# Tile 0 of x loaded first, and TensorE's side work split over each projection output

## The chip, the cores and the metric

One Trainium2 chip, all 8 of its cores. Each core computes one batch entry of 2048 rows by itself, and nothing is exchanged. The metric is the device time of the slowest core in microseconds (us). A trace is one profiled execution of the slowest core, here core 5.

## The reference, cut to what matters

```python
def attn(x):                    # x: (8, 2048, 2048), here already layer-normed
    q, kv = heads(x @ W_q.T), heads(x @ W_kv.T)      # 16 heads of 128
    qf, kvf = normalize(fft(q)), normalize(fft(kv))  # z / sqrt(sum |z|^2)
    qv = qf * cumsum(kvf, axis=1)                    # over the rows
    return ifft(qv).real @ W_o.T
def ffn(x):
    h = square(relu(x @ ternary(W_fc).T))            # hidden 8192
    return rms_norm(h) @ ternary(W_proj).T
x = x + layernorm(attn(layernorm(x)))
x = x + layernorm(ffn(layernorm(x)))
```

## The kernel before

Each engine has its own program, written out by hand, and executes it strictly in its order; semaphores tie the engines together. Stages follow each other: attention's projections with the running sum (0 to 603 us), W_o with the first residual (to about 870), the FFN's first matrix (to about 1770), its second (to the end). The change touches the first stage alone.

**Projection outputs.** The Fourier transform is folded into the weights, two heads (a pair p, 0 to 7) at a time, so that TensorE's product is the spectrum. A step is one pair p and one group g of 512 rows; `STEPS` lists 32 of them in order, `LAST` the last step of each pair. A step has four outputs tt = 0..3 (two of K, two of Q), each one PSUM bank of 128x512 made by 16 matmuls (L434). Output number z = 4*step + tt runs from 0 to 127. Below, "output z" is that. z = -1 stands for what lies ahead of output 0.

**Side work of TensorE.** Three kinds of jobs, made by `aux_jobs` and done by `aux`: ("w", c, j), four 128x128 matmuls (L393) that fold a quarter of the weights of chunk c (four chunks per pair: two of `wkv`, two of `wq`); ("t", t, half), eight 128x128 transposes (L384) that turn half of the normalized rows tile t (128 rows) into `x1T`; ("o", u, j), two matmuls of 128x512 on 64 columns of the array (L398) that fold W_o. All jobs share a ring of three banks, 5 to 7, in the order of the list `FILLS`: job a waits until job a-3 has been copied out. "t" jobs are copied out by ACT (L869, 1024 wide); "w" jobs of chunks 0 and 1 by ACT (L876), later ones by ACT for j = 0, 2 and by DVE for j = 1, 3 (L580); "o" jobs by DVE and ACT in turn. Before, all jobs of output z stand behind its 16 matmuls, on all engines. `TURN[t]` is the output at which tile t is turned; a group g needs its four tiles, so a step's first output waits for that copy.

**Making a tile.** x tile t is loaded by SP (five buffers, tile 4 only after raw weight chunk 3 has landed, tile t >= 5 after tile t-5 is normalized; raw chunks are loaded by POOL with a cast, four buffers, each after the chunk four before it is folded). DVE takes its statistics in `stats_x` at output TURN[t]-2 (L548 to L557), ahead of everything else of that output; ACT scales it in `x1_make` at output TURN[t]-1 (L844 to L858), also first. Tiles 0 to 3 are special: ACT only makes the reciprocal root (`x1_root`, L844, L848), and DVE scales (`x1_first`, L564).

**The rest of a step.** ACT: for K outputs a square and a copy (L918, L921), for Q outputs a copy (L925), the root of the previous step's q at tt = 1 (`q_root`, L896, L900) and of k at tt = 2 (`k_root`, L887, L891). DVE: `k_sum` (L589) and `product` of the previous step (L619 to L630) at tt = 1, `k_scan` (L595 to L603) and `q_sum` (L609, L611) at tt = 3. TensorE adds one matmul at tt = 1 (L407) and one at tt = 2 (L412).

Of the kernel before, what the change touches and what calls it, by code (L numbers as in the profile page):

```python
# [18 lines left out]
NT = 16  # L19
# [5 lines left out]
DMA = 16  # L25
KB = 256


STEPS = [(0, 0), (1, 0), (0, 1), (1, 1), (0, 2), (0, 3), (1, 2), (1, 3)] + [
    (p, g) for p in range(2, 8) for g in range(NG)]  # L30
NS = len(STEPS)
LAST = {p: max(s for s, (q, _) in enumerate(STEPS) if q == p) for p in range(8)}


TURN = [-1, -1, -1, -1, 5, 6, 7, 7, 9, 11, 13, 15, 16, 17, 18, 19]


def aux_jobs():


    jobs = {z: [] for z in range(-1, 4 * NS)}

    def chunk(z, c):
        jobs[z] += [("w", c, j) for j in range(4)]

    def turn(z, t):
        jobs[z] += [("t", t, 0), ("t", t, 1)]

    turn(-1, 0)
    chunk(-1, 0)  # L50
    turn(-1, 1)
    chunk(-1, 1)
    turn(-1, 2)
    turn(-1, 3)
    for z, c in ((0, 2), (0, 3), (1, 4), (2, 5), (3, 6), (4, 7)):
        chunk(z, c)
    for t in range(4, NT):
        turn(TURN[t], t)
    for z, c in ((24, 8), (26, 9), (28, 10), (30, 11)):
        chunk(z, c)  # L60
    for p in range(2, 7):
        for j in range(4):
            s = 8 + 4 * (p - 2) + j
            for tt in range(4):
                jobs[4 * s + tt].append(("w", 4 * (p + 1) + j, tt))
                if p < 6:
                    jobs[4 * s + tt].append(("o", 4 * (p - 2) + j, tt))
    return jobs


JOBS = aux_jobs()
FILLS = [job for z in range(-1, 4 * NS) for job in JOBS[z]]
FILL_NO = {job: a for a, job in enumerate(FILLS)}


# [100 lines left out]
def build_nc():  # L176
# [9 lines left out]
    cblk = nc.dram_tensor("cblk", [P, P + 8], F32, kind="ExternalInput").ap()  # L186
# [8 lines left out]
    with es:  # L195
# [171 lines left out]
        def tensor_program(pe):  # L367
# [55 lines left out]
            for s, (p, g) in enumerate(STEPS):  # L423
                for tt in range(4):
                    if tt == 0:
                        a = FILL_NO[("t", 4 * g + 3, 1)]
                        pe.wait_ge(s_auxA, evac_count(a, True))
                        folded(4 * p + 1)
                    if tt == 2:
                        folded(4 * p + 3)  # L430
                    if s:
                        pe.wait_ge(s_evp, 4 * (s - 1) + tt + 1)
                    for k in range(16):
                        h = pe.matmul(bank(tt), wf[p % 2][:, k, tt * P:(tt + 1) * P], x1T[:, g, k, :],  # L434
                                      start=(k == 0), stop=(k == 15))
                    h.then_inc(s_mm, 1)
                    if tt == 1 and s:
                        norm_q(s - 1)
                    if tt == 2:
                        norm_k(s)  # L440
                    for job in JOBS[4 * s + tt]:
                        aux(job)
# [101 lines left out]
        def vector_program(ve):  # L544
            def stats_x(t):
                ve.wait_ge(s_x[t % NX], DMA * (t // NX + 1))
                for i in range(4):
                    ve.bn_stats(st_x[:, 6 * i:6 * i + 6], xin[t % NX][:, i * T:(i + 1) * T]).then_inc(s_bn, 1)  # L548
                ve.wait_ge(s_bn, 4 * (t + 1))
                if 2 <= t < 6:  # L550
                    ve.wait_ge(s_srs, t - 1)
                    ve.wait_ge(s_x1, t - 1)
                elif t >= 6:
                    ve.wait_ge(s_snm, t - 5)
                ve.bn_aggr(mv_x[t % 2], st_x).then_inc(s_mv, 1)
                ve.wait_ge(s_mv, t + 1)
                ve.tensor_scalar(nm_x[t % 2], mv_x[t % 2][:, 0:1], -1.0, None, op0=ALU.mult).then_inc(s_st, 1)  # L557

            def x1_first(t):

                ve.wait_ge(s_srs, t + 1)
                if t >= 2:
                    ve.wait_ge(s_aux, FILL_NO[("t", t - 2, 1)] + 1)
                ve.tensor_scalar(x1b[t % 2], xin[t % NX], mv_x[t % 2][:, 0:1], rs_x[t % 2],  # L564
                                 op0=ALU.subtract, op1=ALU.mult).then_inc(s_x1, 1)
# [69 lines left out]
            for t in range(4):  # L635
                stats_x(t)
                if t:
                    x1_first(t - 1)
            x1_first(3)
            for s in range(NS):  # L640
                for tt in range(4):
                    z = 4 * s + tt
                    for t in range(4, NT):
                        if TURN[t] - 2 == z:
                            stats_x(t)
                    if tt == 1:
                        k_sum(s)
                    for job in JOBS[z]:
                        aux_evac(job)
                    if tt == 1 and s:  # L650
                        product(s - 1)
                    if tt == 3:
                        k_scan(s)
                        q_sum(s)
# [184 lines left out]
        def scalar_program(se):  # L839
            def x1_root(t):  # L840
                se.wait_ge(s_mv, t + 1)
                if t:
                    se.wait_ge(s_srs, t)
                se.activation(ln_x, mv_x[t % 2][:, 1:2], AF.Ln, bias=eps_ln).then_inc(s_sln, 1)  # L844
                se.wait_ge(s_sln, t + 1)
                if 2 <= t < 6:
                    se.wait_ge(s_x1, t - 1)
                se.activation(rs_x[t % 2], ln_x, AF.Exp, scale=-0.5).then_inc(s_srs, 1)  # L848
# [11 lines left out]
            def aux_evac(job):  # L860
                if not on_act(job):
                    return
                kind, c, j = job
                a = FILL_NO[job]
                b = 5 + a % 3
                se.wait_ge(s_aux, a + 1)
                if kind == "t":
                    g, tl = divmod(c, 4)
                    se.copy(x1T[:, g, 8 * j:8 * j + 8, tl * P:(tl + 1) * P], turn_view(b, j)).then_inc(s_auxA, 1)  # L869
                elif kind == "w":  # L870
                    p, i = divmod(c, 4)
                    if j == 0 and p >= 2:
                        se.wait_ge(s_mm, 4 * (LAST[p - 2] + 1))
                    dst = wf[p % 2][:, 4 * j:4 * j + 4, :].rearrange("p k (m r h e) -> p k m r h e", m=2, r=2, h=2)
                    src = bank(b).rearrange("p (k r e) -> p k r e", k=4, r=2)
                    se.copy(dst[:, :, i // 2, :, i % 2, :], src).then_inc(s_auxA, 1)  # L876
                else:
                    o = 4 * c + j
                    if o >= 4:
                        se.wait_ge(s_ost[o % 4], DMA * (o // 4))  # L880
                    se.copy(ost[o % 4], bank(b)).then_inc(s_auxA, 1)
# [19 lines left out]

            se.wait_ge(s_const, 2 * DMA)
            x1_root(0)
            for job in JOBS[-1]:
                if job[0] == "t" and job[2] == 0 and job[1] < 3:
                    x1_root(job[1] + 1)
                aux_evac(job)
            for s in range(NS):
                for tt in range(4):
                    z = 4 * s + tt  # L910
                    for t in range(4, NT):
                        if TURN[t] - 1 == z:
                            x1_make(t)
                    se.wait_ge(s_mm, z + 1)
                    if tt < 2:
                        if s:
                            se.wait_ge(s_nk, s)
                        se.activation(sqk[:, tt, :], bank(tt), AF.Square).then_inc(s_sqk, 1)  # L918
                        if s >= 2:
                            se.wait_ge(s_scan, 2 * (s - 1))  # L920
                        se.copy(Kt[s % 2][:, tt, :], bank(tt)).then_inc(s_evp, 1)  # L921
                    else:
                        if s >= 2:
                            se.wait_ge(s_pt, 3 * (s - 1))
                        se.copy(Qt[s % 2][:, tt - 2, :], bank(tt)).then_inc(s_evp, 1)  # L925
                    if tt == 1 and s:
                        q_root(s - 1)
                    if tt == 2:
                        k_root(s)
                    for job in JOBS[z]:  # L930
                        aux_evac(job)
# [130 lines left out]
        def sync_program(sp):  # L1062
            def x_load(t):
# [3 lines left out]
                    sp.wait_ge(s_x1, t - NX + 1)  # L1067
                sp.dma_start(out=xin[t % NX], in_=x_in[t * P:(t + 1) * P, :]).then_inc(s_x[t % NX], DMA)

            sp.dma_start(out=tmat[:, :], in_=cmat[:, :]).then_inc(s_const, DMA)  # L1070
            sp.dma_start(out=tblk[:, :], in_=cblk[:, :]).then_inc(s_const, DMA)
            for t in range(NT):
                x_load(t)
            for u in range(16):
                p, half = divmod(u, 2)
# [132 lines left out]
```

## Time and profile before

| | us |
|---|---|
| median of 3 runs | 2724.26 (2721.4 to 2725.64) |
| the profiled execution | 2725.68 |
| its span on core 5 | 2724.1 |
| spans of the 8 cores | 2706.8 to 2724.1 |
| PE busy | 2596.1 (95%) |
| DVE busy | 1907.0 (70%) |
| ACT busy | 1186.8 (44%) |

The span is the time from the first to the last instruction of the core; 1.6 us of the execution lie around it. Busy shares are means over four stages with different limits. In the first stage, from 220 us on, PE is busy without a gap; ahead of that it isn't.

### The profile page before, as it was taken

Reading aid. Unit: us, or ns where it says so; the run is one execution under the profiler, and the core shown is the slowest. Engines: PE = TensorE matmul, PEld = TensorE weight load, DVE = VectorE, ACT = ScalarE, POOL = GpSimd, SP = SyncE. Lnnn points to the kernel's source line nnn. Section 1 sums busy time; section 2 is a strip of 40 time slices with the busy share of each in tenths; the row PEclk is TensorE's granted clock in tenths of the full one; section 3 lists DMA queues with packets and bytes.
Section 4 is the critical chain, followed back from the end, with each engine's and each line's share of the span. In section 5 each row is a group of like instructions: output and inputs, shape, how many; then the busy total and the mean of one; then the engine's idle time right before and its main releaser. Section 6 shows DMA issues by size and latency. Waiting matters only on the chain.

```text
span 2724.1 us, 37274 instructions; the slowest of 8 cores (2706.8 to 2724.1 us)
## 1 busy us (share of the span) xinstructions
PE 2596.1 (95%) x12736; PEld 1215.4 (45%) x12736; DVE 1907.0 (70%) x2177; ACT 1186.8 (44%) x1309; POOL 97.3 (4%) x180
## 2 busy tenths in 40 slices
PE   5789999999989999999999999999999999997988
PEld 3344444444444444444444444444444444443433
DVE  4756666665666777777777777689998988993323
ACT  4754444433445444444444544444454444450000
POOL 0000000000000000000000000000000000000000
PEclk9999999999989999999999999999999999998999
DMA  9314444144432344444544444567677677668996
GB/s 223 121 17 79 94 97 94 27 155 147 140 124 101 70 93 79 92 79 80 98 78 91 80 84 88 100 185 223 192 195 211 195 217 210 200 182 289 307 330 240
DMA packets 133799, 388.48 MB, mean 143 GB/s; under 512 B 7792, under 2 KB 81904, under 8 KB 114672
## 3 DMA queue, kind: packets, MB, share of 16 engines
q1 hardware_dynamic: 106224, 293.82, 33.5%
q0 software_dynamic: 27392, 92.29, 20.5%
q8 instruction: 107, 1.75, 0.3%
q14 instruction: 76, 0.62, 0.1%
HBM read 390.27 MB, written 88.08 MB: 176 GB/s over the span
## 4 chain that ended last, share of the span: by engine, by line
PE 85%; DMA 6%; DVE 4%; issue 3%; ACT 2%; DVEq 0%; ACTq 0%; SPq 0%; POOLq 0%
PE pall L505 32%; PE pall L538 26%; PE pall L434 16%; PE pall L486 7%; DMA regM<-h_scr 5%; DVE gs L662 1%; DVE regM L804 1%; PE pall L393 1%; PE pall L398 1%; PE pall L470 1%; ACT regA L869 1%; PE pall L463 0%; DMA regB<-x_in 0%; PE pall L519 0%; DMA regM<-wkv 0%
## 5 line engine op out<-in xcount | busy, mean ns | idle before, releaser
L505 PE MATMUL pall<-regB,regM 128*128 128x512 bf16 x4096 | 894.3, 379 | 0.0
L505 PEld LDWEIGHTS pall<-regB,regM 128*128 128x128 bf16 x4096 | 400.7, 98 | 469.2
L434 PE MATMUL pall<-regA,regM 128*128 128x512 bf16 x2048 | 470.0, 384 | 13.9 <-ACT regA L869 13.8
L538 PE MATMUL pall<-regB,regM 128*128 128x512 bf16 x2048 | 450.7, 382 | 33.0 <-DMA regM<-h_scr 28.5
L662 DVE TENSOR_REDUCE gs<-regM 128x128 f32<-128x2048 bf16 (+1 forms) x128 | 466.0, 3640 | 0.1
L538 PE MATMUL pall<-regA,regM 128*128 128x512 bf16 x2048 | 446.5, 380 | 5.3 <-DMA regM<-h_scr 5.3
L991 ACT ACTIVATE regM<-pall 128x512 bf16<-128x512 f32 x256 | 152.6, 596 | 434.2 <-PE pall L505 431.4
L538 PEld LDWEIGHTS pall<-regB,regM 128*128 128x128 bf16 x2048 | 200.9, 99 | 280.0 <-issue 45.7
L538 PEld LDWEIGHTS pall<-regA,regM 128*128 128x128 bf16 x2048 | 200.9, 98 | 247.0 <-issue 9.1
L434 PEld LDWEIGHTS pall<-regA,regM 128*128 128x128 bf16 x2048 | 195.5, 99 | 253.6 <-issue 40.6
L941 ACT ACTIVATE regM<-regM 128x2048 bf16<-128x2048 bf16 x128 | 244.2, 1908 | 74.3 <-DVE regB L700 24.3
L771 DVE TENSOR_TENSOR regM<-regM 128x512 bf16<-128x512 bf16 x256 | 108.1, 422 | 196.2 <-ACT regM L991 196.0
L947 ACT ACTIVATE regM<-regM 128x2048 bf16<-128x2048 bf16 x128 | 243.3, 1900 | 0.0
L486 PE MATMUL pall<-regA,regB 128*128 128x512 bf16 x1024 | 232.7, 389 | 0.0
L804 DVE TENSOR_REDUCE regM<-regM 128x128 f32<-128x2048 bf16 x64 | 230.9, 3671 | 0.0
L684 DVE TENSOR_TENSOR regM<-regM,small 128x2048 bf16<-128x2048 bf16 x128 | 156.8, 1225 | 28.8 <-DVE small L680 22.7
L1012 ACT ACTIVATE regM<-regM 128x2048 bf16<-128x2048 bf16 x64 | 120.3, 1905 | 111.3 <-DVE regM L804 110.7
L486 PEld LDWEIGHTS pall<-regA,regB 128*128 128x128 bf16 x1024 | 101.9, 100 | 123.3 <-issue 11.5
L812 DVE BATCH_NORM_STATS2 regM<-pall 128x6 f32<-128x512 f32 x16 | 11.2, 698 | 160.4 <-PE pall L538 160.4
L1021 ACT COPY regM<-pall 128x512 f32<-128x512 f32 x48 | 27.8, 580 | 204.5 <-PE pall L538 202.8
L918 ACT ACTIVATE regM<-pall 128x512 bf16<-128x512 f32 x64 | 38.2, 596 | 171.5 <-PE pall L434 171.5
L1024 ACT ACTIVATE small<-small 128x1 f32<-128x1 f32 x16 | 4.7, 294 | 228.5 <-DVE small L821 228.5
(91 smaller groups left out, 1805.2 us busy)
## 6 DMA issues: line engine op xcount, KB each, us to landing
regM<-h_scr SPq DMA_DIRECT2D x63, 2048.0 KB, 10.6
regM<-wfc POOLq DMA_DIRECT2D x64, 512.0 KB, 5.4
h_scr<-regM SPq DMA_DIRECT2D x32, 1024.0 KB, 6.8
regM<-wproj POOLq DMA_DIRECT2D x64, 512.0 KB, 7.3
regB<-x_in SPq DMA_DIRECT2D x16, 1024.0 KB, 9.1
regM<-x_in SPq DMA_DIRECT2D x16, 1024.0 KB, 6.8
x_scr<-regM SPq DMA_DIRECT2D x16, 1024.0 KB, 4.7
regA<-x_scr SPq DMA_DIRECT2D x16, 1024.0 KB, 18.6
```

Of the source, the lines that this page charges most:

```text
L434: h = pe.matmul(bank(tt), wf[p % 2][:, k, tt * P:(tt + 1) * P], x1T[:, g, k, :], start=(k == 0), stop=(k == 15))
L486: h = pe.matmul(bank(n % 6), vals[:, k, t * P:(t + 1) * P], woq[:, o, k, :], start=(k == 0), stop=(k == 15))
L505: h = pe.matmul(bank((n + 4) % 6), tern[m % 3][:, k, :], x3T[:, k, g * T:(g + 1) * T], start=(k == 0), stop=(k == 15))
L538: h = pe.matmul(bank(fbank(v)), h2t[v % 2][:, m, :], wp[q % 2][:, m, :], start=(m == 0), stop=(m == NM - 1))
L662: ve.tensor_reduce(gs[i % 2][:, 0:w], traw[i % 3].rearrange("p (j n) -> p n j", n=w), axis=AX.X, op=ALU.add, apply_absolute_value=True).th ...
L684: ve.tensor_tensor(a, a, tern_bc(hf_b, i), op=ALU.is_gt).then_inc(s_tm, 1)
L771: ve.tensor_tensor(stage[i % 3][:, 4 * g:4 * g + 4, m % 2, :], r, r, op=ALU.mult).then_inc(s_h2, 1)
L804: ve.tensor_reduce(part4[r % 2][:, c, :], h4[c % 2].rearrange("p (m c) -> p c m", c=P), axis=AX.X, op=ALU.add).then_inc(s_rr, 1)
L941: se.activation(g, traw[i % 3], AF.Sign).then_inc(s_tG, 1)
L947: se.activation(a, traw[i % 3], AF.Abs).then_inc(s_tA, 1)
L991: se.activation(rt[n % 4], bank((n + 4) % 6), AF.Relu).then_inc(s_rl, 1)
L1012: se.activation(h4[c % 2], h2t[v % 2][:, 16 * c:16 * c + 16, :].rearrange("p m c -> p (m c)"), AF.Square).then_inc(s_h4, 1)
```

## The change

- SP issues the load of x tile 0 ahead of the two small tables (`cblk`, `cmat`), not behind them.
- `STEPS` alternates pairs 0 and 1 to their end: steps 5 and 6 become (1, 2) and (0, 3). Pair 0 ends one step later.
- The jobs of an output are in two lists. Those of `MID` stand after its 8th matmul, those of `JOBS` behind its 16th. A chunk has two quarters in each, a tile one half in each; in the later part "w" is in the middle and "o" at the end. DVE and ACT copy the `MID` jobs ahead of the rest of that output's work.
- `TURN` is new: tile 4 from output 5 to 3, tile 5 from 6 to 5, tile 6 from 7 to 6, and so on; later tiles come evenly, every second output, from 8 to 22.
- Chunk 2 moves from output 0 to z = -1, ahead of tile 3; chunk 3 stays at output 0; chunks 8 to 11 move from outputs 24, 26, 28, 30 to 28, 29, 30, 31.
- ACT makes the root of each of tiles 1, 2 and 3 ahead of the copies behind which it stood: two tiles ahead.

```diff
-STEPS = [(0, 0), (1, 0), (0, 1), (1, 1), (0, 2), (0, 3), (1, 2), (1, 3)] + [
+STEPS = [(0, 0), (1, 0), (0, 1), (1, 1), (0, 2), (1, 2), (0, 3), (1, 3)] + [
-TURN = [-1, -1, -1, -1, 5, 6, 7, 7, 9, 11, 13, 15, 16, 17, 18, 19]
+TURN = [-1, -1, -1, -1, 3, 5, 6, 7, 8, 10, 12, 14, 16, 18, 20, 22]
 def aux_jobs():
-    for z, c in ((0, 2), (0, 3), (1, 4), (2, 5), (3, 6), (4, 7)):
-        chunk(z, c)
+    for t, c in ((0, 0), (1, 1), (2, 2), (3, None)):
+        end[-1] += [("t", t, 0), ("t", t, 1)]
+        if c is not None:
+            end[-1] += [("w", c, j) for j in range(4)]
+    for z, c in ((0, 3), (1, 4), (2, 5), (3, 6), (4, 7), (28, 8), (29, 9), (30, 10), (31, 11)):
+        mid[z] += [("w", c, 0), ("w", c, 1)]
+        end[z] += [("w", c, 2), ("w", c, 3)]
     for t in range(4, NT):
-        turn(TURN[t], t)
-    for z, c in ((24, 8), (26, 9), (28, 10), (30, 11)):
-        chunk(z, c)
+        mid[TURN[t]].append(("t", t, 0))
+        end[TURN[t]].append(("t", t, 1))
...
-                jobs[4 * s + tt].append(("w", 4 * (p + 1) + j, tt))
+                mid[4 * s + tt].append(("w", 4 * (p + 1) + j, tt))
                 if p < 6:
-                    jobs[4 * s + tt].append(("o", 4 * (p - 2) + j, tt))
+                    end[4 * s + tt].append(("o", 4 * (p - 2) + j, tt))
@@ tensor_program, inside an output's 16 matmuls
+                        if k == 7:
+                            for job in MID[4 * s + tt]:
+                                aux(job)
@@ vector_program
+            for job in JOBS[-1]:
+                aux_evac(job)
...
+                    for job in MID[z]:
+                        aux_evac(job)
@@ scalar_program
             x1_root(0)
+            x1_root(1)
             for job in JOBS[-1]:
-                if job[0] == "t" and job[2] == 0 and job[1] < 3:
-                    x1_root(job[1] + 1)
                 aux_evac(job)
+                if job in (("t", 0, 1), ("t", 1, 1)):
+                    x1_root(job[1] + 2)
...
+                    for job in MID[z]:
+                        aux_evac(job)
                     se.wait_ge(s_mm, z + 1)
@@ sync_program
+            x_load(0)
+            sp.dma_start(out=tblk[:, :], in_=cblk[:, :]).then_inc(s_const, DMA)
             sp.dma_start(out=tmat[:, :], in_=cmat[:, :]).then_inc(s_const, DMA)
-            sp.dma_start(out=tblk[:, :], in_=cblk[:, :]).then_inc(s_const, DMA)
-            for t in range(NT):
+            for t in range(1, NT):
```

TensorE's order around outputs 0 to 2, before (L384 is a turn, L393 a weight quarter for every four, L434 an output's matmuls):

```order
L384 MATMUL pall<-tmat,regB 128x128 x32
L434 MATMUL pall<-regA,regM 128x512 x16
L393 MATMUL pall<-tmat,regM 128x128 x32
L434 MATMUL pall<-regA,regM 128x512 x16
L393 MATMUL pall<-tmat,regM 128x128 x16
L434 MATMUL pall<-regA,regM 128x512 x16
```

And in the changed kernel, where the same three are L376, L385 and L426:

```order
L376 MATMUL pall<-tmat,regB 128x128 x16
L385 MATMUL pall<-tmat,regM 128x128 x16
L376 MATMUL pall<-tmat,regB 128x128 x16
L426 MATMUL pall<-regA,regM 128x512 x8
L385 MATMUL pall<-tmat,regM 128x128 x8
L426 MATMUL pall<-regA,regM 128x512 x8
L385 MATMUL pall<-tmat,regM 128x128 x8
L426 MATMUL pall<-regA,regM 128x512 x8
L385 MATMUL pall<-tmat,regM 128x128 x8
```

Chunk 2 now stands ahead of tile 3, and an output's 16 matmuls are in two halves with two quarters between them.

DVE's order around a `k_sum` with its `product`, before (outputs 8 to 12; L548 to L557 are a tile's statistics, L589 is `k_sum`, L619 to L630 `product`, L595 begins `k_scan`):

```order
L548 BN_STATS small<-regB 128x6 x4
L555 BN_AGGR small<-small 128x2
L557 TENSOR_SCALAR small<-small 128x1
L589 TENSOR_TENSOR regM<-regM 128x512
L619 TENSOR_TENSOR regM<-regM 128x1024
...
L630 COPY regB<-regM 1x2x512 x2
L548 BN_STATS small<-regB 128x6 x4
L555 BN_AGGR small<-small 128x2
L557 TENSOR_SCALAR small<-small 128x1
L595 TENSOR_TENSOR regM<-regM 128x1024
```

And in the changed kernel (L543 to L552 the statistics, L584 `k_sum`, L614 to L625 `product`, L590 begins `k_scan`, L604 and L606 are `q_sum`):

```order
L584 TENSOR_TENSOR regM<-regM 128x512
L614 TENSOR_TENSOR regM<-regM 128x1024
...
L625 COPY regB<-regM 1x2x512 x2
L543 BN_STATS small<-regB 128x6 x4
L550 BN_AGGR small<-small 128x2
L552 TENSOR_SCALAR small<-small 128x1
L590 TENSOR_TENSOR regM<-regM 128x1024
...
L604 TENSOR_TENSOR regM<-regM 128x1024
L606 TENSOR_TENSOR regM<-regM 128x512
L543 BN_STATS small<-regB 128x6 x4
```

The rows look alike, but the statistics behind `product` belonged to the tile turned two outputs after an odd output, and now to the one turned at the next step's first output: tile 10 is turned in the middle of output 12 and has its statistics at output 10, behind the `product` of output 9.

## Rows read from the trace of the kernel before

**Rows 1.** Who PE waited for, 0 to 900 us: total, times, longest.

```profile
PE pall L434 <- ACT regA L869: 13.8, 4, 6.8
PE pall L393 <- ACT regM L876: 11.6, 9, 1.8
```

**Rows 2.** Stretch: length, busy PE, PEld, DVE, ACT, POOL; granted clock; DMA share, GB/s.

```profile
36.00:100.00 64.00, 48.56 (x309) 25.32 (x310) 37.87 (x70) 37.38 (x59) 3.17 (x6) 0.89 0.81 218
```

**Rows 3.** Timeline of PE, start: start, length, what, idle before and releaser.

```profile
33.42 1.05 PE L384 MATMUL pall<-tmat,regB 128*128 128x128 bf16 x16 [1.84 <-DVE regB L564]
36.69 5.30 PE L434 MATMUL pall<-regA,regM 128*128 128x512 bf16 x16 [2.23 <-ACT regA L869]
...
45.57 3.62 PE L434 MATMUL pall<-regA,regM 128*128 128x512 bf16 x16
```

**Rows 4.** Timeline of DVE, the scaling of tiles 2 and 3.

```profile
27.62 1.35 DVE L564 TENSOR_SCALAR regB<-regB,small 128x2048 bf16<-128x2048 f32 x1 [2.03 <-ACT small L848]
31.93 1.34 DVE L564 TENSOR_SCALAR regB<-regB,small 128x2048 bf16<-128x2048 f32 x1 [2.96 <-ACT small L848]
```

**Rows 5.** SP's issue of x tile 4 with its landing; POOL's of weight chunk 6.

```profile
L1068 SPq DMA_DIRECT2D regB<-x_in x1: 328/328/328, 33.5 to 33.5; - x1
...
DMA to landing us min/median/max: 10.0/10.0/10.0
```
```profile
44.73 0.53 POOL L1044 DMA_DIRECT2D regM<-wq  x1 [13.38 <-PE pall L393]
```

**Rows 6.** Timeline of ACT, 74 to 83 us.

```profile
74.91 0.58 ACT L918 ACTIVATE regM<-pall 128x512 bf16<-128x512 f32 x1
...
75.85 0.61 ACT L896 ACTIVATE regM<-pall 128x512 f32<-128x512 f32 x1
...
77.08 1.91 ACT L869 COPY regA<-pall 128x1024 bf16<-128x1024 bf16 x2
78.88 0.30 ACT L844 ACTIVATE small<-small,tblk 128x1 f32<-128x1 f32 x1
...
82.02 0.28 ACT L844 ACTIVATE small<-small,tblk 128x1 f32<-128x1 f32 x1
```

**Rows 7.** Timeline of DVE, 75 to 91 us.

```profile
75.78 2.47 DVE L548 BATCH_NORM_STATS2 small<-regB 128x6 f32<-128x512 f32 x4
...
78.91 0.43 DVE L589 TENSOR_TENSOR regM<-regM 128x512 bf16<-128x512 bf16 x1
79.25 0.68 DVE L619 TENSOR_TENSOR regM<-regM 128x1024 bf16<-128x1024 bf16 x1
...
83.05 2.47 DVE L548 BATCH_NORM_STATS2 small<-regB 128x6 f32<-128x512 f32 x4
...
87.14 0.69 DVE L595 TENSOR_TENSOR regM<-regM 128x1024 bf16<-128x1024 bf16 x1 [0.92 <-ACT regM L891]
...
90.73 0.69 DVE L609 TENSOR_TENSOR regM<-regM 128x1024 bf16<-128x1024 bf16 x1
```

**Rows 8.** Timeline of PE, a turn of tile 7, outputs 8, 16, 20, 30 to 32.

```profile
88.11 0.61 PE L384 MATMUL pall<-tmat,regB 128*128 128x128 bf16 x8 [3.19 <-ACT regA L869]
...
93.39 9.96 PE L434 MATMUL pall<-regA,regM 128*128 128x512 bf16 x32 [1.95 <-ACT regA L869]
...
135.30 6.03 PE L434 MATMUL pall<-regA,regM 128*128 128x512 bf16 x16 [6.80 <-ACT regA L869]
...
161.00 8.59 PE L434 MATMUL pall<-regA,regM 128*128 128x512 bf16 x32 [2.83 <-ACT regA L869]
...
211.89 7.07 PE L434 MATMUL pall<-regA,regM 128*128 128x512 bf16 x32
218.80 0.39 PE L393 MATMUL pall<-tmat,regM 128*128 128x128 bf16 x4
219.11 0.41 PE L398 MATMUL pall<-regM,tmat 128*64 128x512 bf16 x2
219.45 3.63 PE L434 MATMUL pall<-regA,regM 128*128 128x512 bf16 x16
```

More of the change, by code:

```diff
@@ L32 @@
 LAST = {p: max(s for s, (q, _) in enumerate(STEPS) if q == p) for p in range(8)}
-TURN = [-1, -1, -1, -1, 5, 6, 7, 7, 9, 11, 13, 15, 16, 17, 18, 19]
+TURN = [-1, -1, -1, -1, 3, 5, 6, 7, 8, 10, 12, 14, 16, 18, 20, 22]
 def aux_jobs():
[L41 to L54, printed above, removed]
-    for z, c in ((0, 2), (0, 3), (1, 4), (2, 5), (3, 6), (4, 7)):
-        chunk(z, c)
+    mid = {z: [] for z in range(-1, 4 * NS)}
+    end = {z: [] for z in range(-1, 4 * NS)}
+    for t, c in ((0, 0), (1, 1), (2, 2), (3, None)):
[5 more added lines that the diff above has]
+        end[z] += [("w", c, 2), ("w", c, 3)]
     for t in range(4, NT):
-        turn(TURN[t], t)
-    for z, c in ((24, 8), (26, 9), (28, 10), (30, 11)):
-        chunk(z, c)
+        mid[TURN[t]].append(("t", t, 0))
+        end[TURN[t]].append(("t", t, 1))
     for p in range(2, 7):
@@ L64, in aux_jobs @@
             for tt in range(4):
-                jobs[4 * s + tt].append(("w", 4 * (p + 1) + j, tt))
+                mid[4 * s + tt].append(("w", 4 * (p + 1) + j, tt))
                 if p < 6:
-                    jobs[4 * s + tt].append(("o", 4 * (p - 2) + j, tt))
-    return jobs
-JOBS = aux_jobs()
-FILLS = [job for z in range(-1, 4 * NS) for job in JOBS[z]]
+                    end[4 * s + tt].append(("o", 4 * (p - 2) + j, tt))
+    return mid, end
+MID, JOBS = aux_jobs()
+FILLS = [job for z in range(-1, 4 * NS) for job in MID[z] + JOBS[z]]
 FILL_NO = {job: a for a, job in enumerate(FILLS)}
```

## The prediction, made before the changed kernel ran

> **What bounds the kernel now.** I read the page first: PE is busy 95% of the span, so PE's order sets the time, and a change can gain only PE's idle time or its time at the lower clock. Then the list of what PE waited for [rows 1]: nearly all of it ahead of 220 us, and of three kinds. Ahead of outputs it waits for ACT's copies of turned tiles (four times, 13.8 us, once 6.8), and nine times for a copy of a weight quarter (11.6 us); the first tiles come on top [rows 3]. Third, the windows: in 36 to 100 us PE is busy 48.6 of 64 us and its mean granted clock is 0.89 [rows 2]. The timeline shows where: output 0's 16 matmuls take 5.30 us, output 1's 3.62 [rows 3]; those of outputs 8 and 9 take 9.96, and a warm pair 7.07; output 16 takes 6.03 [rows 8]. So after a wait there are 1.5 to 2.9 us more at 1.2 GHz. Last, the steady part: from 218.80 on one weight quarter and one "o" job cost 0.31 and 0.34, and an output 3.46 from start to start, without a gap [rows 8].
>
> My measure is the start of output 32: **215.34 us** before (211.89 plus half of 6.91, the distance to 218.80 [rows 8]). Behind it nothing waits on the early part, so what is gained there should reach the end.
>
> **x tile 0 first.** The first turned tile needs DVE to scale tile 0, and DVE takes tile 1's statistics ahead of that, so tile 1's landing sets it, not tile 0's. The bytes ahead of tile 1 stay the same. Bounds: nothing, or up to 1 us if the tables' many small packets now overlap tile 0's. I take 0.3 us gained.
>
> **Roots two tiles ahead.** DVE idled 2.03 and 2.96 us for ACT's roots of tiles 2 and 3 [rows 4]. Both roots move ahead of four copies, so both scalings come about 2 us earlier. Late next is ACT itself: it still has all copies, now with two of chunk 2's (0.53 us each) ahead of tile 3's two (0.9 each, from the pair that begins at 77.08 and ends where 78.88 begins [rows 6]). Adding these copies up, tile 3 is in place at about 36.9, before 36.69. Output 0 starts unchanged, but chunk 2 is already folded.
>
> **Outputs 0 to 7.** PE's own work: 3.46 an output, 0.9 for a chunk or a tile (sixteen small matmuls take 1.05 with the last one's latency [rows 3]), about 0.21 for a norm's one matmul of the same width. With chunk 3 split, PE finds both quarters' banks free; output 1 starts near 42.5 and no longer at 45.57. Now tile 4 counts. It landed at 43.5 (issued 33.5, 10.0 to land [rows 5]). Chunk 6's load, issued at 44.73, now goes out at about 34.5, since chunk 2 is folded then, and shares the DMA engines with tile 4: between 0 and 3.5 us later, so 43.5 to 47. DVE meets that load at output 1, ahead of its copies of chunk 4. I take 45, which costs PE under 1 us at output 2.
>
> Prices of ACT [rows 6]: square and copy 0.94 (74.91 to 75.85), a root 1.23, a tile's two copies 1.80, `x1_make` 3.14 (78.88 to 82.02). Prices of DVE [rows 7]: statistics 3.13 (75.78 to 78.91), `product` 3.80, `k_scan` 3.59. Outputs 1 to 7 hold for ACT 8 weight copies (4.2), their own copies and squares (about 5.0), three roots (3.7), five `x1_make` (tiles 4 to 8, 15.7) and four turned tiles (7.4): 36 us. PE has 31 there. So ACT is the bound: small waits at outputs 2, 4 and 5 (0.8, 0.9 and 2.0) follow, and then the large one. `x1_make` of tile 8 stands ahead of tile 7's copies; counted through, ACT ends them at 84.8 while PE is through at 78.4. Output 8 starts at **85** with 6.4 us of idle ahead of it (93.39 before) and, as at 135.30 [rows 8], some 2.4 us of slow clock. So 8.4 us are gained by here.
>
> **Outputs 8 to 23.** Before, 6.80 us of idle at output 16, the crowded turns 16 to 19 with 2.83 at output 20, and 2.4 and 1.5 us of slow clock stood here [rows 8]. With a turn every second output PE's work of a step is 13.84 + 0.42 + 1.8 = 16.0 us. But the order on DVE closes a loop. From the end of `x1_make` for the tile turned in the middle of a step's first output: turn 0.45, half an output 1.73, other half of the turn 0.45, next output and norm 3.67, then on ACT (held up by `x1_make` of the next tile until some 1.5 us after that) square and copy 0.94 and `q_root` 1.23, on DVE `product` 3.80 and statistics 3.13, on ACT `x1_make` 3.14. That is **20.0 us a step** against PE's 16.0. The first round: output 9 starts at 91.8, its `q_root` ends at 98.7 (behind `x1_make` of tile 9 to 96.5), `product` at 102.5, the statistics of tile 10 at 105.7, its `x1_make` at 108.8. PE is in the middle of output 12 at 105.2 and waits 3.6. Outputs 16 and 20 follow 20 us apart, at 128.8 and 148.8, with 4 us of wait each: 11.7 in all. From the last, 2.6 to the end of output 20, then 3.67, 4.57 (tile 15) and 3.46 set output 24 at 163.1. Each wait may also let the clock fall: nothing (behind the 3.19 of idle at 88.11 [rows 8] a turn's half still took 0.61, the warm time) up to the 2.4 us of output 16. I take 0.75 each, which puts output 24 at 165.3.
>
> **Outputs 24 to 31.** Four bare outputs with norms 14.3, then four with a split chunk 17.8, and about 0.3 us of waits; the waits on weight copies (at most 1.8 each [rows 1]) that stood behind four of these outputs go. Output 32 starts at 165.3 + 14.3 + 17.8 + 0.3 = **197.7**. The gain is 215.34 - 197.7 = 17.6, plus the 0.3 of the start, less 0.9 that I set aside for handovers between engines which a sum overlooks: **17.0 us**.
>
> **Outputs 32 to 111.** Same work, other order: the weight quarter inside the output, the "o" pair after it. The ring looks one and a half outputs back; DVE's latest copy there comes some 6.7 us after an output with `product`, and PE wants that bank after 10: no wait. Of the changeovers, quarter to "o" takes 0.31 where four such matmuls at the pace of sixteen [rows 3] take 0.22, and the pair 0.34 where two at an output's pace take 0.43; together 0.65, exactly four and two at full pace. So I cost the split at nothing, with -0.09 and +0.34 per "o" output as bounds: below, if the 0.09 goes; above, twice the 0.17 by which one matmul's 0.38 exceeds its pace.
> The "o" matmuls use half the array's columns (128*64 in the row). The Trainium skill, TensorEngine Tiling (Array Packing), Key Properties, says that a change of the tiling mode drains TensorE. Both kernels change it twice per "o" job, but now each drain lies against 512-column matmuls: by that rule the time would lie toward the upper bound, which is rival 2.
>
> **The sum.** Against the profiled execution: 2725.7 - 17.0 = 2708.7. That execution lies 1.4 above the median of 2724.26, so the median becomes 2707.3.
>
> **Rivals.**
> 1. No loop: DVE and ACT keep up, and PE's waits at 12, 16 and 20 are missing. For it: DVE is busy only 37.9 of 64 us in [rows 2]. Against it: the order is strict, and every price in the loop has a row. Gain 17.0 + 11.7 + 2.3 = 31, time 2693.
> 2. Drains, on the other side: each of the 64 "o" jobs behind a 512-column matmul costs up to 0.34 more. 64 x 0.34 = 21.8 against 17.0: 2729, slower. It decides from 17.0 / 64 = 0.27 per job. Against it: in [rows 8] the jobs sit at full pace between the same neighbours. At 0.09 per job it would be 2713.
> 3. The early loads bind: tile 4 at 47 or later and tiles 7 and 8 behind chunks 8 and 9, which also go out earlier; DVE then stands at outputs 1, 5 and 6 and output 8 starts near 91 instead of 85. For it: the DMA share is 0.81 in [rows 2]. Against: tile 8 is wanted only at 75. Time 2713 to 2715.
> 4. The gain does not arrive: rival 3's later output 8 (6 us) together with 2.4 us of slow clock at each of the three waits and at two of the earlier ones (5 + 4.8 beyond what I took) leaves about 2 us, 2722. For it: all three engines stand within 15% of each other at outputs 1 to 7. Against: both losses would have to come at once.
>
> **How the numbers follow.** Forecast 0.59 (2707.3, itself 2702 to 2713: slow clock nothing or 2.4 at all three, tile 4 at 43.5 or 47, 1 us at the start), rival 1 0.08, rival 2 0.06, rival 3 0.18, rival 4 0.09. A measurement can tell about 0.2% of this kernel, 5.4 us. Rival 2 is counted as slower, up to where its price is a little over the 0.34. Faster 0.59 + 0.08 + 0.18 = 0.85, within 0.2% (2718.8 to 2729.7) 0.09, slower 0.06. The range leaves out rival 1's centre, rival 4 and rival 2: 2699 to 2716.
>
> **What would show it.** Output 0 starts near 37 with chunk 2 folded ahead of it; output 8 starts at 84 to 87 after the longest wait, for a turned tile's copy; in the middle of outputs 12, 16 and 20 turns wait about 4 us for L857 of ACT; output 32 starts at 196 to 200; from there outputs follow each other at 4.1 us as before. It would be wrong if the "o" outputs took over 4.2 us, if statistics on DVE waited for a DMA after 50 us, or if the waits at 12, 16 and 20 were absent.

## The result and the profile after

The changed kernel takes 0.9966 of the time before, 95% interval 0.9951 to 0.9981. On the median of before's nine runs, 2725.64, that is 2716.4 us, and on the 2724.26 from which the prediction started, 2715.0: a gain of 9.3 (5 to 13 by the interval). The forecast was 17.0 and 2707.3, with a range up to 2716, so the gain is about half of it. The profiled execution took 2718.82, its slowest core spans 2717.2 (core 0). In about half of the changed kernel's executions one die ran at a lower clock and took some per cent longer; the ratios leave those runs out, and where a trace below has such a die, only the other one's cores are read.

Who PE waited for, 0 to 900 us of the changed kernel (total, times, longest), as [rows 1] before:

```profile
PE pall L376 <- DVE regB L559: 16.9, 1, 16.9
...
PE pall L376 <- ACT regB L857: 13.9, 4, 4.7
PE pall L426 <- ACT regA L868: 8.4, 2, 6.5
...
PE pall L385 <- DVE regM L575: 2.4, 1, 2.4
...
PE pall L385 <- ACT regM L875: 2.3, 4, 0.8
```

The two kinds that the change goes for shrank: waits on a weight quarter's copy by ACT from 11.6 to 2.3 us, waits of an output for turned tiles from 13.8 to 8.4. A line that before's list does not have is new: turns that wait for ACT's scaling of a tile (L857), 13.9 us in four waits. PE's timeline, output by output, answers to [rows 3] and [rows 8]:

```profile
35.54 1.89 PE L426 MATMUL pall<-regA,regM 128*128 128x512 bf16 x8 [1.93 <-ACT regA L868]
...
48.56 0.61 PE L385 MATMUL pall<-tmat,regM 128*128 128x128 bf16 x8 [2.44 <-DVE regM L575]
...
85.77 3.28 PE L426 MATMUL pall<-regA,regM 128*128 128x512 bf16 x8 [6.52 <-ACT regA L868]
...
109.42 1.01 PE L376 MATMUL pall<-tmat,regB 128*128 128x128 bf16 x8 [4.34 <-ACT regB L857]
110.23 3.02 PE L426 MATMUL pall<-regA,regM 128*128 128x512 bf16 x8
...
131.45 1.01 PE L376 MATMUL pall<-tmat,regB 128*128 128x128 bf16 x8 [4.35 <-ACT regB L857]
132.26 3.62 PE L426 MATMUL pall<-regA,regM 128*128 128x512 bf16 x8
...
154.72 1.01 PE L376 MATMUL pall<-tmat,regB 128*128 128x128 bf16 x8 [4.67 <-ACT regB L857]
155.53 3.62 PE L426 MATMUL pall<-regA,regM 128*128 128x512 bf16 x8
```

Every wait that the prediction named is there, in its place: ahead of output 8 (6.52), in the middle of outputs 12, 16 and 20 (4.34, 4.35, 4.67), and the one in output 2 for a copy that DVE makes behind tile 4's statistics (2.44). What the rows show beside it is their price: eight matmuls behind such a wait take 3.02 to 3.62 us, where a warm eight take 1.89 (the row at 35.54).

From output 32 on:

```profile
204.64 1.89 PE L426 MATMUL pall<-regA,regM 128*128 128x512 bf16 x8
206.37 0.39 PE L385 MATMUL pall<-tmat,regM 128*128 128x128 bf16 x4
206.59 1.89 PE L426 MATMUL pall<-regA,regM 128*128 128x512 bf16 x8
208.41 0.41 PE L390 MATMUL pall<-regM,tmat 128*64 128x512 bf16 x2
208.75 1.90 PE L426 MATMUL pall<-regA,regM 128*128 128x512 bf16 x8
```

Output 32 takes 208.75 - 204.64 = 4.11 us, before 219.45 - 215.34 = 4.11. From the first "o" job to the last of the 64 it is 266.45 us before and 266.44 now, within 0.01 on all 8 cores: the split costs nothing there.

**A marker for all cores.** The first pair of matmuls for W_o (the only ones on 128*64, L390 here, L398 before) comes 3.77 us behind the start of output 32 in both kernels, and can be read on every core:

| first W_o pair, us, cores 0 to 7 | | median |
|---|---|---|
| before | 215.0, 216.0, 217.4, 216.2, 215.8, 219.1, 216.7, 218.1 | 216.5 |
| changed | 208.4, 208.7, 208.5, 208.3, 209.2, 208.3, 208.3, 208.8 | 208.5 |

So 8.0 us are gained by output 32 on the median core, and 10.8 on core 5, the one whose trace the prediction read: it was the last of the eight in the profiled execution of before. After that, the cores spread again by what PE waits for loads of the hidden rows in the last stage (two of the changed kernel's cores, 0 and 3):

```profile
PE pall L533 <- DMA regM<-h_scr: 36.0, 17, 8.5
...
PE pall L533 <- DMA regM<-h_scr: 19.2, 12, 5.9
```

Before, these waits were 20.4 to 33.8 us, mean 26.6; now 19.2 to 36.0, mean 26.5. They are no effect of the change, but they choose the slowest core.

### The profile page after: what moved, and what is told of

Read it like the earlier page. It is cut to its first block, busy times and chain, and to the rows that moved or that the text cites. A ratio compares the mean times of both kernels' runs of the same rounds, so it can differ in the third digit from the quotient of the medians.

```text
span 2717.2 us, 37274 instructions; the slowest of 8 cores (2695.1 to 2717.2 us)
## 1 busy us (share of the span) xinstructions
PE 2595.7 (96%) x12736; PEld 1211.5 (45%) x12736; DVE 1908.4 (70%) x2177; ACT 1188.8 (44%) x1309; POOL 98.7 (4%) x180
## 3 DMA queue, kind: packets, MB, share of 16 engines
q1 hardware_dynamic: 106224, 293.82, 36.5%
q0 software_dynamic: 27392, 92.29, 23.6%
## 4 chain that ended last, share of the span: by engine, by line
PE 80%; DMA 8%; DVE 7%; issue 3%; ACT 2%; DVEq 0%; SPq 0%; ACTq 0%; POOL 0%; POOLq 0%
PE pall L500 32%; PE pall L533 22%; PE pall L426 15%; PE pall L481 7%; DMA regM<-h_scr 6%; DVE regM L803 2%; DVE gs L661 2%; DMA regB<-x_in 1%; PE pall L385 1%; PE pall L390 1%; PE pall L465 1%; DVE small L543 1%; PE pall L458 0%; DMA regM<-wq 0%; ACT regM L1014 0%
## 5 line engine op out<-in xcount | busy, mean ns | idle before, releaser
L426 PE MATMUL pall<-regA,regM 128*128 128x512 bf16 x2048 | 482.7, 383 | 8.4 <-ACT regA L868 8.4
L533 PE MATMUL pall<-regA,regM 128*128 128x512 bf16 x2048 | 445.6, 380 | 10.8 <-DMA regM<-h_scr 10.7
L993 ACT ACTIVATE regM<-pall 128x512 bf16<-128x512 f32 x256 | 152.7, 597 | 434.1 <-PE pall L500 431.0
L533 PEld LDWEIGHTS pall<-regA,regM 128*128 128x128 bf16 x2048 | 200.3, 98 | 252.2 <-issue 13.9
L426 PEld LDWEIGHTS pall<-regA,regM 128*128 128x128 bf16 x2048 | 191.5, 99 | 225.2 <-issue 30.0
L811 DVE BATCH_NORM_STATS2 regM<-pall 128x6 f32<-128x512 f32 x16 | 11.2, 699 | 157.8 <-PE pall L533 157.8
L715 DVE BATCH_NORM_STATS2 small<-pall 128x6 f32<-128x512 f32 x64 | 43.2, 694 | 77.4 <-PE pall L481 77.1
## 6 DMA issues: line engine op xcount, KB each, us to landing
regM<-h_scr SPq DMA_DIRECT2D x63, 2048.0 KB, 10.8
regA<-x_scr SPq DMA_DIRECT2D x16, 1024.0 KB, 17.9
```

The lines of the kernel that those rows point to most:

```text
L533: h = pe.matmul(bank(fbank(v)), h2t[v % 2][:, m, :], wp[q % 2][:, m, :], start=(m == 0), stop=(m == NM - 1))
L993: se.activation(rt[n % 4], bank((n + 4) % 6), AF.Relu).then_inc(s_rl, 1)
```

## The experiments

Theory and rival. The theory: the places of the waits were right, and three sizes were wrong, namely the slow clock behind them, the length of the loop, and the core that stood for the kernel. The rival: something else holds PE at outputs 8 to 24 (ACT or DVE short of time whatever their order, or loads). Times of the marker are medians of the 8 cores unless told otherwise. Experiments 1 to 4 ran on one chip, 5 to 7 on another, and each ratio compares with executions of before on the same chip. Experiments 1, 3, 4 and 6 have no ratio, and only their traces are read. A marker is read from one trace, and traces differ already ahead of the edits: the first turn comes between 16.3 and 19.0 us on the cores of the nine traces.

**1. PE kept busy in the three waits.** 18 matmuls whose results are overwritten go in front of the three turns:

```diff
                         if k == 7:
+                            if 4 * s + tt in (12, 16, 20):
+                                a = FILL_NO[MID[4 * s + tt][0]]
+                                aux_free(a)
+                                for kk in range(18):
+                                    pe.matmul(bank(5 + a % 3), wf[p % 2][:, kk % 16, 0:P], x1T[:, g, kk % 16, :],
+                                              start=True, stop=True)
                             for job in MID[4 * s + tt]:
```

> The changed kernel with 18 extra matmuls of 128x512 (3.9 us, results overwritten) put in front of the turns in the middle of outputs 12, 16 and 20, where PE waits 4.3 to 4.7 us. Theory A (what was mis-sized is the slow clock behind these waits, some 1.5, 2.5 and 2.7 us on the profiled core of the changed kernel, against 0.75 each in the prediction): with PE busy the clock stays up, the matmuls behind take 1.89 for eight again, and the first pair for W_o, at 208.3 to 209.2 us on the 8 cores of the changed kernel, comes at 201 to 203, though PE does 11.7 us more work. Rival B (the ring of DVE and ACT is simply longer than summed, the clock costs little): it stays at 208 or comes later.

The marker comes at 203.7 to 206.5, median 205.1, and so 3.3 us earlier with 11.7 us more work. The turns of outputs 12, 16 and 20 on the profiled core (7):

```profile
109.88 0.61 PE L376 MATMUL pall<-tmat,regB 128*128 128x128 bf16 x8 [0.47 <-ACT regB L863]
...
131.06 0.61 PE L376 MATMUL pall<-tmat,regB 128*128 128x128 bf16 x8 [0.75 <-ACT regB L863]
...
152.57 0.61 PE L376 MATMUL pall<-tmat,regB 128*128 128x128 bf16 x8 [1.10 <-ACT regB L863]
```

The turns are warm again (0.61, not 1.01), and the granted clock is 1.00 in 109.8 to 113.5 and 131.0 to 136.0 us, where the changed kernel has 0.58 (109.4 to 113.1) and 0.50 (131.4 to 136.4). DVE and ACT have the same work as there, so what is gained is the clock. The marker was expected at 201 to 203, and missed that. One reason is that this trace comes to the turn in output 12 some 1.2 us later than the changed kernel's (medians 111.1 and 110.0), which the edit did not cause, as that turn still waits 0.46 us for ACT. From that turn to the marker it takes 94.0 us on every core, the changed kernel 97.5 to 99.3, median 98.4: the slow clock costs 4.4 us.

The rounds are 21.18 and 21.51 us long even when warm (21.2 and 21.5 on all 8 cores), and not 20.0 as I had added up. The first of them on ACT and DVE of core 7:

```profile
109.64 0.57 ACT L933 CAST regM<-pall 128x512 bf16<-128x512 f32 x1
...
110.38 0.69 DVE L610 TENSOR_TENSOR regM<-regM 128x1024 bf16<-128x1024 bf16 x1 [0.45 <-ACT regM L933]
...
111.52 2.47 DVE L549 BATCH_NORM_STATS2 small<-regB 128x6 f32<-128x512 f32 x4
...
114.88 0.29 ACT L849 ACTIVATE small<-small,tblk 128x1 f32<-128x1 f32 x1 [0.53 <-DVE small L558]
...
120.51 0.69 DVE L620 TENSOR_TENSOR regM<-regM 128x1024 bf16<-128x1024 bf16 x1 [1.40 <-ACT regM L905]
...
124.32 2.48 DVE L549 BATCH_NORM_STATS2 small<-regB 128x6 f32<-128x512 f32 x4
...
127.69 0.29 ACT L849 ACTIVATE small<-small,tblk 128x1 f32<-128x1 f32 x1 [3.79 <-DVE small L558]
...
130.82 0.56 ACT L933 CAST regM<-pall 128x512 bf16<-128x512 f32 x1
```

ACT's copy of output 11 (L933) stands behind `x1_make` of tile 10. It releases `q_sum` on DVE (L610), and behind that stand tile 11's statistics (L549). They release tile 11's `x1_make` on ACT (from 114.88), behind which stand the square and copy of output 13 and `q_root`. That releases `product` (L620), behind it stand tile 12's statistics, and these release tile 12's `x1_make`, which ends where the last row begins. So the loop holds two tiles' statistics and scalings on DVE and ACT, 130.82 - 109.64 = 21.18 us, and no instruction of TensorE. The prediction's path went through the turn and output 13 instead, and knew the first `x1_make` only as 1.5 us of delay. In the changed kernel the slow clock brings TensorE into the loop: tile 11's `x1_make` starts there at 115.26, directly behind ACT's copy of tile 10's second half, and the round is 22.03. The rival had a share in it: DVE and ACT together are longer than summed.

**2. Statistics ahead of `product`.**

```diff
-                        if TURN[t] - 2 == z:
+                        if TURN[t] - (3 if t >= 10 else 2) == z:
                             stats_x(t)
```

> The changed kernel with one number changed: DVE takes the statistics of tiles 10 to 15 three outputs ahead of the turn, not two, so ahead of the running k_sum and product and not behind them. Theory A (the loop product, statistics, scaling, turn, next q root closes over DVE's order): the waits of 4.3, 4.35 and 4.7 us in outputs 12, 16, 20 shrink to under 1 us each and their slow clock goes with them; the first pair for W_o comes at 188 to 192 us, and the kernel at 2696 to 2701 against 2724 before. Rival B (ACT or DVE is short of time there, whatever the order): waits of 3 us or more stay, and the pair comes after 204.

On cores 4 to 7 the marker is at 191.4 to 192.1, 17 us ahead of the changed kernel. The kernel takes 0.9888 of before (0.9862 to 0.9915, from two executions), 30.6 us less. Core 4:

```profile
86.82 3.57 PE L426 MATMUL pall<-regA,regM 128*128 128x512 bf16 x8 [6.33 <-ACT regA L868]
...
107.19 0.61 PE L376 MATMUL pall<-tmat,regB 128*128 128x128 bf16 x8 [0.46 <-ACT regB L857]
107.64 1.89 PE L426 MATMUL pall<-regA,regM 128*128 128x512 bf16 x8
...
123.84 0.61 PE L376 MATMUL pall<-tmat,regB 128*128 128x128 bf16 x8 [0.46 <-ACT regB L857]
124.29 1.89 PE L426 MATMUL pall<-regA,regM 128*128 128x512 bf16 x8
```

The waits fall from over 4 us to 0.46 (0.74 in output 20), no clock is lost behind them, and a round is 123.84 - 107.19 = 16.65, PE's own 16.0 and the rest of the wait. All engines have the same work to do as in the changed kernel: only the place of some statistics in DVE's order differs. That settles that the order closes the loop, and refutes the rival in its strong form, that DVE or ACT are short of time whatever their order. The marker is where it was expected; the total, 0.9888 of 2724 or 2694, is 2 us under the expected 2696 to 2701.

**3. The tables first again.**

```diff
-            x_load(0)
-            sp.dma_start(out=tblk[:, :], in_=cblk[:, :]).then_inc(s_const, DMA)
             sp.dma_start(out=tmat[:, :], in_=cmat[:, :]).then_inc(s_const, DMA)
-            for t in range(1, NT):
+            sp.dma_start(out=tblk[:, :], in_=cblk[:, :]).then_inc(s_const, DMA)
+            for t in range(NT):
```

> The changed kernel with the tables' loads ahead of x tile 0 again, as before. Theory A (this order is why the first turn began at 16.9 to 17.4 us in the changed kernel and at 18.15 before, because tile 1 lands earlier): the first turn returns to about 18.1 and output 0 starts about 1 us later than the changed kernel's 35.5 to 35.9. Rival B (as predicted, the order is worth 0.3 us or less): both stay within 0.4 us.

Cores 0 to 3: the first turn at 18.09, 18.13, 17.70, 17.78 (changed: 16.91, 17.67, 17.40, 16.33). DVE on core 0 of this kernel, and then of the changed one, where tiles 0 and 1 land:

```profile
9.66 2.47 DVE L543 BATCH_NORM_STATS2 small<-regB 128x6 f32<-128x512 f32 x4 [8.44 <-DMA regB<-x_in]
...
13.55 2.47 DVE L543 BATCH_NORM_STATS2 small<-regB 128x6 f32<-128x512 f32 x4 [0.80 <-DMA regB<-x_in]
```

```profile
8.67 2.47 DVE L543 BATCH_NORM_STATS2 small<-regB 128x6 f32<-128x512 f32 x4 [7.47 <-DMA tmat<-cmat]
...
12.36 2.47 DVE L543 BATCH_NORM_STATS2 small<-regB 128x6 f32<-128x512 f32 x4 [0.59 <-DMA regB<-x_in]
```

Between these two traces tile 1 lands 1.2 us earlier with tile 0 in front, the first turn comes 0.8 us earlier in the mean of four cores, and output 0 starts 0.9 us earlier. That looks like theory A, but the other traces don't bear it out. Experiments 1, 2, 4, 6 and 7 all load tile 0 first, and their first turn comes at 17.7 to 17.9 us in the mean of the cores; here, with the tables first, it is 17.9, and in before's trace 17.9. The changed kernel's own 17.2 is an early start of one execution. So no gain from the order of the loads is shown, and rival B stands. The marker of these four cores, 208.15 to 208.75, is that of the changed kernel too.

**4. New tables without the split.** `JOBS[z] = MID[z] + JOBS[z]`, `MID` empty.

> The changed kernel with every middle job put back behind the 16 matmuls of its output, on PE, DVE and ACT; new table of turns, steps and chunks kept. Theory A (the split removes the waits on a weight quarter's copy, and costs half an output, 1.73 us, in each round of the loop): waits of 1.2 to 1.8 us return at outputs 1 to 4 and 28 to 31, some 10 us in all, while the waits for the turned tiles at outputs 12, 16, 20 fall to about 2.6 us; the first pair for W_o comes at 209 to 214 us. Rival B (the split brings nothing, everything gained comes from turns and steps): it comes at 203 to 208.

Marker 214.1 to 217.1, median 215.7: only 0.8 us ahead of before. Its waits, 0 to 230 us:

```profile
PE pall L387 <- ACT regM L877: 13.1, 10, 2.3
PE pall L378 <- ACT regB L859: 8.7, 3, 3.5
PE pall L428 <- ACT regA L870: 7.9, 2, 5.9
```

The ten waits on weight copies are back, and the three for scaled tiles are 8.7 instead of some 13.4, since the turn stands half an output later. So theory A holds for the waits, though the marker lies beyond its 209 to 214. Its other claim, that the split costs half an output in each round, does not hold: the rounds here are 21.17 and 21.52 us on all 8 cores, the warm ones of experiment 1, although the turns behind the waits are slow (1.05 to 1.87 us for sixteen transposes, 1.05 warm). That is the loop without TensorE once more. The new tables alone are worth nearly nothing: 0.8 us is less than the cores' spread.

**5. The split alone, on the kernel before.** Steps, turns and chunks as before; half of each chunk and of each tile, and the later weight quarters, in the middle.

```diff
+    def split(z, c):
+        mid[z] += [("w", c, 0), ("w", c, 1)]
+        jobs[z] += [("w", c, 2), ("w", c, 3)]
...
+        mid[TURN[t]].append(("t", t, 0))
+        jobs[TURN[t]].append(("t", t, 1))
...
-                jobs[4 * s + tt].append(("w", 4 * (p + 1) + j, tt))
+                mid[4 * s + tt].append(("w", 4 * (p + 1) + j, tt))
```

> The kernel before with the split alone: old steps, turns and places of the chunks, but half of each chunk's quarters and of each tile in the middle of the output, and the later weight quarters there too. Theory A (the split removes most of the nine waits of up to 1.8 us on weight copies, and the waits for turned tiles stay): the first pair for W_o, at 215.0 to 219.1 on the 8 cores of before, comes at 206 to 211, and the kernel 5 to 10 us under before. Rival B (the split is worth nothing without the new turns; what is saved is waited for at output 8 and 16): it stays at 214 or later.

Marker 204.1 to 208.2, median 206.7; 0.9959 of before (0.9945 to 0.9973), 11.2 us less. Both are a little better than theory A had them. The split by itself gives as much as the whole change, on the marker 1.8 us more. It keeps the old wait ahead of output 16, and the waits for a scaled tile in the middle of outputs 11 and 15 are only 0.61 us, since before's odd turns put the statistics ahead of `product` (core 7):

```profile
103.50 0.61 PE L391 MATMUL pall<-tmat,regB 128*128 128x128 bf16 x8 [0.61 <-ACT regB L870]
...
129.48 3.57 PE L441 MATMUL pall<-regA,regM 128*128 128x512 bf16 x8 [6.39 <-ACT regA L881]
```

**6. Chunk 6 loaded only behind tile 4.**

```diff
+                if r == 6:
+                    gp.wait_ge(s_x[4], DMA)
```

> The changed kernel, where POOL loads weight chunk 6 only once x tile 4 has landed. Theory A (chunk 6's load, now issued some 10 us earlier than before, shares the DMA engines with tile 4 and delays it, for which DVE and then PE wait in output 2, 1.3 and 2.4 us on the two cores looked at): tile 4 lands before 43 us and that wait goes; the large wait at output 8 takes back what is saved, since ACT sets it, so the first pair for W_o comes no more than 1 us earlier. Rival B (tile 4 lands as late without it): the wait in output 2 stays above 1 us.

Half of it holds. Tile 4's statistics begin at 41.8 to 44.2, median 42.7, against 43.6 to 45.4, median 43.9; the wait in output 2, 0.87 to 2.66 us on six cores of the changed kernel, is left on two (0.22 and 0.79). But the marker, expected no more than 1 us earlier, comes 3.8 us later, at 208.5 to 213.6, median 212.3. PE now waits for chunk 6 itself, on all 8 cores, and behind that the clock is slow on five of them (core 4):

```profile
55.20 1.01 PE L385 MATMUL pall<-tmat,regM 128*128 128x128 bf16 x8 [3.70 <-DMA regM<-wq]
56.00 1.06 PE L376 MATMUL pall<-tmat,regB 128*128 128x128 bf16 x8
56.86 2.63 PE L426 MATMUL pall<-regA,regM 128*128 128x512 bf16 x8
```

Chunk 6's early load does delay tile 4, by 1.2 us, and is worth more than that: its late landing stops PE for up to 3.70 us.

**7. Early statistics, and tile 8 turned at output 9.**

```diff
-TURN = [-1, -1, -1, -1, 3, 5, 6, 7, 8, 10, 12, 14, 16, 18, 20, 22]
+TURN = [-1, -1, -1, -1, 3, 5, 6, 7, 9, 10, 12, 14, 16, 18, 20, 22]
...
-                        if TURN[t] - 2 == z:
+                        if TURN[t] - (3 if t >= 8 else 2) == z:
```

> The changed kernel with statistics three outputs ahead of the turn for tiles 8 to 15, and tile 8 turned at output 9, not 8, so that its scaling on ACT stands behind tile 7's copies and not ahead of them. Theory A (one scaling, 3.1 us, stands in ACT's order between PE and output 8; DVE's order closes the later loop): the wait ahead of output 8, 6.3 to 6.5 us, falls to 3.2 to 3.5, the later three stay under 1 us, the first pair for W_o comes at 187 to 190 us, and the kernel at 2690 to 2697 against 2724 before, 2 to 4 us under the version with early statistics alone. Rival B (tile 8's later turn opens a new wait at outputs 9 to 12 of as much): the pair comes at 191 or later.

Core 3:

```profile
83.50 7.03 PE L426 MATMUL pall<-regA,regM 128*128 128x512 bf16 x24 [3.41 <-ACT regA L868]
...
104.02 0.61 PE L376 MATMUL pall<-tmat,regB 128*128 128x128 bf16 x8 [0.92 <-ACT regB L857]
```

The wait ahead of output 8 falls to 3.41 (2.47 to 3.42 on the 8 cores), and the marker to 186.9 to 189.6, median 187.8, some 4 us ahead of experiment 2. The total is 0.9892 of before (0.9875 to 0.9908), 29.5 us less, which cannot be told from experiment 2's 0.9888: the last stage's waits for hidden rows, 23.6 to 33.9 us on its cores, are larger than the difference. So the 2 to 4 us that were expected between the two are seen at the marker and not in the total. Both versions beat the changed kernel by about 20 us.

## Why the prediction was partly wrong

The direction and the places of the waits stand; the gain was 9.3, not 17.0. The steps that failed are the price of the slow clock behind the waits and the length of the loop. By the prediction's steps:

| on the profiled core | predicted | measured |
|---|---|---|
| output 8 starts | 85 | 85.77 |
| turn in output 12 | 108.8 | 109.42 |
| in output 16 (slow clock counted) | 129.6 | 131.45 |
| in output 20 (slow clock counted) | 150.3 | 154.72 |
| output 32 starts | 197.7 | 204.64 |

Of the 6.9 us at output 32, 0.6 stand ahead of the turn in output 12. The loop brought 2.7 (21.18 + 21.51 for 40.0, by experiment 1), the slow clock 2.7 (98.99 us from that turn to the marker, 94.02 in experiment 1, so 5.0 for 2.3), and the last 0.9 stand between output 20 and output 32.

The price of the slow clock rested on one row, the turn at 88.11 that is warm behind 3.19 us of idle [rows 8]. The next half turn in the same trace is not:

```profile
89.03 1.01 PE L384 MATMUL pall<-tmat,regB 128*128 128x128 bf16 x8 [0.31 <-ACT regA L869]
```

Outputs 8 and 9 behind it take 9.96 us where a warm pair takes 7.07. The clock did fall there, only somewhat later, so the row gave no ground for "nothing".

- **Slow clock behind a wait: mis-sized.** I took 0.75 us for each of outputs 12, 16, 20. In the trace after, the turn and the half output behind each wait run at or near 1.2 GHz: 0.4 + 1.13, 0.4 + 1.73 and 0.4 + 1.73 us. With what is slow in the second halves, it is 1.5, 2.4 and 2.7 us up to the norm's matmul in outputs 13, 17 and 21 (7.56, 8.48 and 8.78 us from the turn, 6.07 warm), 6.6 in all against 2.3. Of these, 4.4 us arrive at the marker on the median core and 5.0 on this one; the rest is hidden while ACT and DVE are late anyway. The Trainium skill, TensorE: Matmul & The Clock Gate, "The HAM clock gate (the 'warmup' mystery)", says that idling lowers the clock and that activity raises it, between the same two levels; the trace agrees, and experiment 1 shows that work without any use keeps it up (granted clock 1.00). The upper bound of 2.4 each was the right end of my range.
- **The loop: mis-sized, and in part another path.** 20.0 us a round by its parts, 21.2 and 21.5 when warm (experiment 1). I had set aside 0.9 us for handovers in the whole stage, and one round alone overran its sum by 1.2 to 1.5. The sum led through TensorE's turn and output 13; the rows of experiment 1 show a loop of ACT and DVE alone, with the statistics and the scaling of both tiles of a round. That `product` and the statistics behind it close it was right, as experiment 2 shows.
- **The baseline: mis-read.** 215.34 is core 5's. The median core had its marker 2.6 us earlier (216.5 against 219.1), and core 5 was behind from the slow clock around outputs 7 to 9 on. A gain read at one point of the slowest core's trace holds that core's bad luck; 10.8 became 8.0 on the median. How much of this shows in the total stays open, as the last stage chooses the slowest core.
- **x tile 0 first:** 0.3 predicted, and no gain shown (experiment 3). **Roots two tiles ahead:** output 0 starts at 35.54 on this core with chunk 2 folded, at 34.8 to 37.1 on the 8 cores (before 34.4 to 36.7), near the 36.9 of the sum. Neither the roots nor chunk 2's place was tried alone.
- **Outputs 0 to 7** came close at their end, the steps less so. The waits ahead of output 8 and in output 5 came as summed (6.52 and 1.96 us), but the one in output 5 is for a copy by DVE, not by ACT, and output 2's was put under 1 us and is 2.44 here. The slow clock behind output 8's wait was put at 2.4 us and measures 1.4 (3.28 for 1.89), 1.7 on the other cores.
- **Outputs 32 on** were right: 4.11 us an output, and the same 266.4 us over all 64. Rival 2 falls. The Trainium skill, TensorEngine Tiling (Array Packing), Key Properties, says that a change of the tiling mode drains TensorE. What a drain costs cannot be seen apart here; next to 512-column matmuls it is no more than next to 128-column ones.
- **Rival 1** falls, since the waits came. **Rival 3** falls: output 8 started at 84.9 to 86.8 on all cores. **Rival 4** came in part: its slow clock behind the three waits came (6.6 us for its 7.2), its late loads did not.

Which part brought what, by the marker's medians: the split 9.8 alone, the new tables with the load order and the roots 0.8 alone, both together 8.0. So the tables seem to cost 1.8 us on top of the split; this is from one trace each, on two chips, and the ratios 0.9959 and 0.9966 do not tell the two kernels apart. The tables replace the wait ahead of output 16 by a loop that bites three times, and one order of DVE, changed by one output, is worth another 17.

## What to carry to other kernels

Count a loop through all engines in their fixed orders, and compare its length with the bound engine's work per round: shares of busy time (here DVE 40.9 and ACT 36.5 of the 60 us from 100 to 160) don't show it, and moving one small job to the other side of a long one can open or close it. Follow every engine's order for a whole round: the path that closes the loop may leave out the engine that waits. Price each expected wait of TensorE with the slow clock behind it; waits of 4.3 to 4.7 us brought 1.5 to 2.7 us here. And take a baseline for a stage from the median core, not from the one that happened to be slowest.

## What was not expected of the hardware

Adding 54 matmuls made the stretch from the turn in output 12 to the first "o" job 4.4 us shorter (94.0 for 98.4), because they filled idle time ahead of matmuls that otherwise ran at 1.2 GHz. And the start is less repeatable than the order of the first loads could matter: the first turn came in the mean at 17.2 us in the changed kernel's trace and at 17.7 to 17.9 in five others with the same order, which was enough to make a pair of traces look like a gain of 0.8 us.
